# Max-pooling into two lanes: one maximum for two gathered tiles, and the list of long rows kept in memory

### What does this kernel compute?

```python
h = input @ weight
out = jnp.maximum(adj @ h + bias, 0.0)
# _graph_pool: for every node the maximum of out over its neighbours
masked = jnp.where(adj_blk[:, :, None] != 0, out[None, :, :], neg)
return (None, jnp.max(masked, axis=1))
```

### Which lines change?

The maximum of a turn now has two gathered tiles as input and two lanes as output: lane 0 (new, zeroed) and `pooled`, which lie side by side in the arena. After each stretch one operation merges lane 0 into `pooled`, and GpSimd waits for the merge before it scatters. Lane 0 takes the place where the list of long rows lay, so the list goes to memory; two row numbers are loaded at the start, and one word more for each row opened. The part of x that was loaded during the loop had its place there too, so all of x is loaded after the second merge.

```diff
-        LIST_END = 16
-        rows_list = view(0, 16384, I32)[0:1, :]
+        lanes = view(0, 32768, F32).rearrange("p (l i f) -> p l i f", l=2, f=F)
+        lane0 = lanes[:, 0]
...
+        long_ids = control[0:1, 3, 0:4]
...
@@ SyncE
-            sp.dma_start(rows_list[:, 0:N - HEAD * P], rows_flip[0:T - HEAD, :]).then_inc(sem("rows_in"), 16)
+            sp.dma_start(long_dram[:, 0:N - HEAD * P], rows_flip[0:T - HEAD, :]).then_inc(sem("rows_in"), 16)
             sp.wait_ge(sem("rows_in"), 16)
-            sp.dma_start(rows_list[:, bass.ds(far, HEAD * P)], rows_flip[T - HEAD:T, :]).then_inc(sem("rows_in"), 16)
+            sp.dma_start(long_dram[:, bass.ds(far, HEAD * P)], rows_flip[T - HEAD:T, :]).then_inc(sem("rows_in"), 16)
+            sp.wait_ge(sem("rows_in"), 32)
+            sp.dma_start(long_ids[:, 0:2], long_dram[:, 0:2]).then_inc(sem("rows_in"), 16)
...
-            sp.dma_start(xr[LIST_END:P], x_rows[LIST_END:P]).then_inc(sem("xr_in"), 16)
+            long_rows = sp.value_load(control[0:1, 1, 1:2], min_val=0, max_val=N)
+            with sp.If(long_rows > 2):
+                with sp.Fori(2, long_rows) as n:
+                    wait_reg(sp, sem("column"), n)
+                    sp.dma_start(long_ids[:, bass.ds(n & 3, 1)], long_dram[:, bass.ds(n, 1)]).then_inc(sem("rows_in"), 16)
+            sp.wait_ge(sem("listed"), LISTED["all_max"])
+            sp.dma_start(xr, x_rows).then_inc(sem("xr_in"), 16)
             sp.wait_ge(sem("pool_put"), 16 * T)
             sp.dma_start(pooled, pool_dram.rearrange("(i q) f -> q i f", q=P)).then_inc(sem("pooled_in"), 16)
-            sp.wait_ge(sem("pooled"), 1)
-            sp.dma_start(xr[0:LIST_END], x_rows[0:LIST_END]).then_inc(sem("xr_in"), 16)
@@ GpSimd
-            wait_reg(pool, sem("used"), far * BODY + SLOTS)
+            pool.wait_ge(sem("listed"), LISTED["far_max"])
...
-            wait_reg(pool, sem("used"), rounds * BODY + SLOTS)
+            pool.wait_ge(sem("listed"), LISTED["all_max"])
@@ ScalarE
-            act.wait_ge(sem("rows_in"), 32)
+            act.wait_ge(sem("rows_in"), 48)
...
-                    n = act.value_load(rows_list[:, bass.ds(r, 1)], min_val=0, max_val=N - 1)
+                    wait_reg(act, sem("rows_in"), r * 16 + 32) if not isinstance(r, int) else None
+                    n = act.value_load(long_ids[:, bass.ds(r & 3, 1)], min_val=0, max_val=N - 1)
@@ VectorE
+            c.up(nc.vector.memset(lane0[:, 0:T // 2, :], 0.0))
...
+            c.up(nc.vector.memset(lane0[:, T // 2:T, :], 0.0))
...
                     dve.wait_ge(sem(f"gathered{s % SLOTS}"), r * (BODY // SLOTS * 16) + s // SLOTS * 16 + 16)
-                    dve.wait_ge(sem("used"), r * BODY + SLOTS + s)
-                    nc.vector.tensor_tensor(tile(pooled, i), tile(pooled, i), gathered[:, s % SLOTS, :], ALU.max
-                                            ).then_inc(sem("used"), 1)
-                    if s % 2 == 1 and HALVES[s // 2] is not None:
+                    if s % 2 == 0:
+                        continue
+                    dve.wait_ge(sem("used"), r * BODY + SLOTS + s - 1)
+                    both = lanes[:, :, bass.ds(i, 1), :].rearrange("p l o f -> p (l o) f")
+                    nc.vector.tensor_tensor(both, both, gathered[:, s % SLOTS - 1:s % SLOTS + 1, :], ALU.max
+                                            ).then_inc(sem("used"), 2)
+                    if HALVES[s // 2] is not None:
...
+            dve.wait_ge(sem("used"), far * BODY + SLOTS)
+            nc.vector.tensor_tensor(pooled[:, 0:FAR, :], pooled[:, 0:FAR, :], lane0[:, 0:FAR, :], ALU.max
+                                    ).then_inc(sem("listed"), 1)
...
+            dve.wait_ge(sem("used"), rounds * BODY + SLOTS)
+            nc.vector.tensor_tensor(pooled[:, FAR:T, :], pooled[:, FAR:T, :], lane0[:, FAR:T, :], ALU.max
+                                    ).then_inc(sem("listed"), 1)
...
-            dve.wait_ge(sem("xr_in"), 32)
+            dve.wait_ge(sem("xr_in"), 16)
```

More of the change, by code:

```diff
@@ L105, in sb @@
             return ctx.enter_context(nc.sbuf_tensor(name, shape, dt))
-        LISTED = {x: k + 1 for k, x in enumerate(('member', 'pos', 'lists', 'turns', 'word_id', 'passed', 'flat', 'rows_flip', 'control'))}
+        LISTED = {x: k + 1 for k, x in enumerate(('member', 'pos', 'lists', 'turns', 'word_id', 'passed', 'flat', 'rows_flip', 'control', 'far_max', 'all_max'))}
         MADE = {x: k + 1 for k, x in enumerate(('ident', 'key_col', 'tri', 'ids', 'turn_of'))}
@@ L116, in build @@
         rows_dram = nc.dram_tensor("score_rows", (3, 2, HEADS, N), BF16).ap()
+        long_dram = nc.dram_tensor("long_rows", (1, N), I32).ap()
         list_dram = nc.dram_tensor("sorted_lists", (N, ROW), I32).ap()
@@ L1674, in _ @@
                 c.up(nc.vector.tensor_tensor(d, d, one, ALU.add, saturate=False))
-            dve.wait_ge(sem("xr_in"), 64)
+            dve.wait_ge(sem("xr_in"), 48)
             c.up(nc.vector.tensor_tensor(xr[:, HEAD:T, :], xr[:, HEAD:T, :], x1_far, ALU.add))
```

### What did one profiled run look like?

One profiled execution on the slowest core, in us unless ns is written; L12 is line 12 of the kernel. 1 busy time (PEld: TensorE's weight loads), 2 busy tenths in 40 slices (PEclk: granted clock), 3 DMA queues, 4 the chain that ended last, 5 costly groups with the idle time before them and its releaser, 6 DMA issues.

```text
span 1944.9 us, 32031 instructions
## 1 busy us (share of the span) xinstructions
PE 1321.6 (68%) x8487; PEld 864.1 (44%) x8487; DVE 1463.0 (75%) x3539; ACT 681.5 (35%) x1336; POOL 846.8 (44%) x909
## 2 busy tenths in 40 slices
PE   4799992045556555553687766449998897767777
PEld 3566661034445444452464444345555791111111
DVE  5899995168888888887678888872224627999998
ACT  3666620000000000000567777330000207777676
POOL 0000004277776777750056666400000306887855
PEclk9899995555555555555798889769998797988889
DMA  4899933042121111142113222300000300222211
GB/s 132 281 313 314 328 106 49 9 90 49 50 49 44 49 50 49 50 56 75 50 38 70 48 46 58 111 1 1 1 1 1 104 5 13 42 44 55 44 46 42
DMA packets 123048, 144.03 MB, mean 74 GB/s; under 512 B 20978, under 2 KB 106291, under 8 KB 122553
## 3 DMA queue, kind: packets, MB, share of 16 engines
q1 hardware_dynamic: 97120, 92.56, 15.2%
q0 software_dynamic: 25824, 50.18, 11.7%
HBM read 125.00 MB, written 17.66 MB: 73 GB/s over the span
## 4 chain that ended last, share of the span: by engine, by line
PE 31%; DVE 24%; issue 20%; POOL 8%; DVEq 8%; DMA 6%; ACT 1%; SPq 0%; ACTq 0%; POOLq 0%
PE ps L988 9%; PE ps L580 9%; POOL arena L659 4%; PE ps L1043 4%; PE ps L1155 3%; DVE arena L1790 3%; DVEq L1458 3%; PE ps L1003 3%; DVE arena L1836 3%; DMA arena<-unit_rows,arena 3%; DVE arena L1796 2%; DVE ps L1450 2%; POOL sorted_lists L615 2%; POOL small L722 1%; DVEq L1576 1%
## 5 line engine op out<-in xcount | busy, mean ns | idle before, releaser
L1043 PE MATMUL ps<-ident_bf,arena 128*128 128x128 bf16 x2272 | 267.2, 312 | 246.9 <-DVE small L1450 213.1
L1043 PEld LDWEIGHTS ps<-ident_bf,arena 128*128 128x128 bf16 x2272 | 230.1, 146 | 284.3 <-DVE small L1450 249.9
L638 POOL DMA_INDIRECT arena<-v_table,index_now x320 | 306.3, 957 | 99.2 <-issue 67.4
L1182 PE MATMUL ps<-arena 128*65 128x512 f32 x384 | 208.3, 669 | 45.8 <-DVE arena L1796 45.6
L988 PE MATMUL ps<-arena,adj 128*128 128x385 bf16 x1024 | 212.1, 330 | 9.8 <-DVEq L1239 9.8
L714 POOL DMA_INDIRECT arena<-head_rows,arena x144 | 178.5, 1239 | 63.5 <-issue 35.3
L659 POOL DMA_INDIRECT arena<-unit_rows,arena x144 | 139.2, 967 | 119.2 <-DVE arena L1603 43.0
L1280 DVE MAX8 arena<-ps 128x8 f32<-128x512 f32 x256 | 177.1, 692 | 9.7 <-PE ps L1003 6.9
L1450 DVE CUSTOM_DVE_ANT_0 ps<-arena,ps,small 128x2048 f32<-128x2048 f32 x71 | 167.2, 2355 | 17.1 <-issue 13.2
L1450 DVE CUSTOM_DVE_ANT_0 ps<-arena,ps 128x2048 f32<-128x2048 f32 x71 | 163.1, 2296 | 19.1 <-PE ps L1043 12.6
L580 PE MATMUL ps<-arena,adj 128*128 128x384 bf16 x1024 | 170.3, 328 | 6.8 <-DVEq L1702 6.8
(11 more groups left out here) (271 smaller groups left out, 2364.9 us busy)
## 6 DMA issues: line engine op xcount, KB each, us to landing
arena<-adj_t SPq DMA_DIRECT2D x128, 512.0 KB, 5.3
arena<-v_table,index_now POOLq DMA_INDIRECT x320, 2.5
x_rows<-arena SPq DMA_DIRECT2D x2, 2048.0 KB, 11.5
arena<-unit_rows,arena POOLq DMA_INDIRECT x144, 2.6
arena<-head_rows,arena POOLq DMA_INDIRECT x144, 3.2
head_rows<-arena SPq DMA_DIRECT2D x1, 2112.0 KB, 6.8
unit_rows<-arena SPq DMA_DIRECT2D x1, 2096.0 KB, 6.6
v_table<-arena POOLq DMA_DIRECT2D x32, 64.0 KB, 4.8
```

Source lines behind the costliest of these rows:

```text
L638: pool.indirect_dma_start(gathered[:, s % SLOTS, :], None, table, bass.IndirectOffsetOnAxis(index_now[:, s:s + 1].bitcast(U32), 0)).then_i ...
L1043: ins = nc.tensor.matmul(ps[:, 4 * half + t // 4, (t % 4) * P:(t % 4 + 1) * P], column[:, tt:tt + 1].to_broadcast([P, P]), ident_bf[:], st ...
L1182: ins = nc.tensor.matmul(ps[0:FH + 1, 4 + b * 2 + h, :], cp[:, t, h, :], work3[w][:, h, :], start=(t == 0), stop=(t == T - 1))
```

### How long did it take before?

| what | value |
|---|---|
| median of 3 runs | 1949.18 us (1947.85 to 1949.65) |
| profiled execution, time | 1946.48 us |
| profiled execution, span | 1944.9 us |
| VectorE busy | 1463.0 us (75%) |
| TensorE busy | 1321.6 us (68%) |
| GpSimd busy | 846.8 us (44%) |
| maxima of the loop (line 1461), 320 | 93.6 us, 293 ns each |
| halves of long rows (line 1450), 2 x 71 | 167.2 and 163.1 us |
| gathers of the loop (line 638), 320 | 306.3 us, 957 ns each |
| waits of GpSimd ahead of those gathers | 99.2 us, of which 30.3 us until a maximum |

### What happened to the run time?

Change in run time: -0.61%.

| | before | after |
|---|---|---|
| median of 20 runs | 1950.36 us (1947.85 to 1964.41) | 1940.55 us (1935.38 to 1951.72) |
| ratio | | 0.9939, 95% interval 0.992 to 0.9958 |
| profiled execution, time / span | 1946.48 / 1944.9 us | 1951.72 / 1950.1 us |
| from the first gather of the loop to the addition of x | 494.7 us | 482.7 us |
| from there to the end of the span | 1056.5 us | 1072.7 us |

What follows compares the result with a forecast made beforehand. VectorE paced the pooling loop, with GpSimd close behind and limiting it after fusion. 10 + 4 + 4.4 - 4.5 - 1.5 = 12.4 us, perhaps 1.5 more from stalls: about 14 us, giving 1935.5 us, range 1928 to 1944.

Steps and rivals of the forecast that it cites:

- GpSimd would cap the gain of the loop: Pooling loop: GpSimd's gathers set 20.5 us a round, so the 20 rounds give about 10 us, not 30 to 48.
- What VectorE would need alone: Pooling loop: with the fused maximum at 0.42 us, VectorE alone would come to about 19 us a round.
- Rounds and stretch ends give 14 us, with 1.5 us more from short stalls: Pooling loop: about 10 us from 20 rounds, 2 us at each stretch's end, perhaps 1.5 us from GpSimd's few stalls.
- Merges cost 4.5 us: After each stretch: merging lane 0 costs VectorE 2.8 and 1.7 us, for 2560 and 1536 columns.
- One more transfer for the list costs 1.5 us: Before the first long row: the list's additional transfer delays it 2.5 us, of which 1.5 us is charged.
- The word per row: Opening rows: asked 6.5 us ahead, arrives under 3; if it takes 8, 71 rows cost 106 us; slower kernel 0.05.
- The zero fills fall into waits: Zeroing for the new lane: the fills fall into waits; no cost was charged in the sum.
- The wait for x, 4.4 us, goes: End of pooling: VectorE's 4.46 us wait for the last part of x vanishes, as x is sent two rows earlier.

### Why was the prediction right, and which sizes were off?

**The main cause.** Before, VectorE set the pace of the pooling loop; fusing two maxima of 0.61 us into one of 0.42 us took it off that place, and GpSimd's gathers hold the loop now. With only the fusion undone (both maxima again into one tile, merges and loads left as changed) the stretch from the first gather to the addition of x took 493.6 us against 482.7: the fusion is worth 10.9 of the 12.0 us measured there. Two gathers fewer in a round saved 50.3 us in the changed kernel and 0.3 us in the kernel before, so the new limit is GpSimd's issue of gathers, 1.25 us each.

**GpSimd would cap the gain of the loop: right.** The prediction read 5.12 us for four gathers, 20.5 us a round, against VectorE's 21.0. The changed kernel ran at 20.56 us a round in the first stretch (394.71 to 579.75 us, 9 rounds) and 20.5 in the second (613.01 to 838.53 us, 11 rounds).

**What VectorE would need alone: mis-sized, without effect.** About 19 us a round was forecast. With two gathers fewer, a long half and its turn followed the last after 2.71 us where it had been 3.05, and two turns in a row took 1.08 us where they had taken 2.10. The same place in the next round came 17.72 us later (441.64 to 459.36 us there), with one wait of 0.31 us for a gather in it. The price of the operation itself was right: 0.42 us estimated, 422 ns measured. But fewer instructions also closed the gaps of 0.22 and 0.67 us between them. The Trainium skill, on the page "VectorE: DVE Perf Modes", section "The TRN2 errata — SBUF-src ops pay a fixed extra latency per instruction", has (N+151)/0.96 ns for an fp32 addition of N columns, which is 291, 424, 1757 and 2824 ns for the four sizes of the maximum here. The traces agree: 291, 422, 1752 and 2822 ns. By that rule the fusion saves only the fixed part once; the gaps came on top.

**Rounds and stretch ends give 14 us, with 1.5 us more from short stalls: measured 13.45.** But it lay elsewhere. The first stretch gave 8.65 us, for it also began without the 1792 KB of x that the kernel before loaded at 397 us: gathers issued in the loop's first 10 us landed after up to 5.7 us before, and after 2.5 us in the changed kernel. With the fusion undone and the load of x left moved, the first stretch was still 2.2 us shorter than before. The second gave 4.80 where 7.5 was forecast. Its last gathers, empty places of the list in which all 128 partitions read one and the same row, landed 7.4 us after their issue. Before, the last gather took 6.7 us to land and VectorE was late enough to hide it: after 405 us no maximum waited for a gather. In the changed kernel the last ones waited. With the empty places pointing to different rows the landing fell to 2.5 us and the stretch by 7.9 us in all. This is a cost of the old kernel that the faster VectorE laid open.

**Merges cost 4.5 us: too low, measured 6.0.** The merges took the 2.82 and 1.75 us forecast. But the first one stands behind the last half of a long row, and the second stretch begins only after the scatters. The kernel before started to scatter 0.86 us after its last maximum (589.81 to 590.67); the changed one does 5.46 us after it (582.32 to 587.78), for GpSimd waits for a half of 2.4 us that has nothing to do with the tiles. A merge placed ahead of that half was not tried.

**One more transfer for the list costs 1.5 us: measured nothing.** The first long half started at 401.04 us, before at 401.17. The two writes now go to memory and occupied SyncE's queue for 0.37 and 0.33 us, where writing into one partition took 0.98 and 0.82; that pays for the third transfer, which occupied it for 0.26. The word per row, the forecast's strongest way to a slower kernel, never held ScalarE: all its waits to open a column ended with TensorE's masks, but for the first.

**The zero fills fall into waits: not the second one.** It takes 1.77 us on VectorE ahead of the signal that frees the slots. GpSimd idled 1.34 us ahead of the first gather where it had idled 0.98, so the loop starts 0.36 us later. The same 1.33 to 1.34 us stand in all six executions with the fill, and 0.98 us in both without it.

**The wait for x, 4.4 us, goes: right.** It went whole. With 16 partitions of x loaded late again, a wait of 7.72 us stood in the same place and the stretch took 7.4 us more.

**The sum.** The forecast of 14 us stands against 12.0 measured on the stretch: 13.45 + 4.54 - 6.01, with nothing for the list. The list's 1.5 us, charged and not paid, and the 1.5 us too little for the merges cancel, which is luck. At the addition of x 11 us were left in these two executions, since the loop starts 1.02 us later; 0.36 us of that is the zero fill, and the rest is no more than the start varies between executions. The forecast of 1935.5 us compares with a median of 1940.55, and with 1938.9 for the 13 executions without the long scatter.

### What carries over to other kernels?

When two engines are within 3% of each other, price the second before the first is made faster: of about 3.3 us a round that VectorE gained here, 0.5 could be kept. Count what an operation does for its neighbours: fusing two saves dispatch gaps and address registers as well as its fixed cost, and a merge put behind unrelated work makes its consumer wait for both. A gather whose empty places all point to one row is slow just where the list runs out; it stays hidden until the consumer is fast. And before a time is put down to a change, look for a race elsewhere: here 0.1 us in the order of two instructions far behind the change goes with 12 us.

### What did the runs show of the hardware?

- A gather of 128 rows of 512 bytes lands 2.5 us after its issue (the median). Where all partitions read the same row, in the last gathers of the loop, it took 6.7 us before and 7.4 us after, 5.9 to 7.3 us in four variants, and 2.5 us again once the rows differed. The Trainium skill, on the page "DMA: Bandwidth & Descriptors", section "Anatomy of one DMA — SWDGE (gpsimd) path", gives about 2.0 + bytes / 436e3 in us, an estimate of 2.15 us for these 64 KB; the trace has 2.5 us for different rows. Its moving part would be 0.15 us, so the 5 us of the shared row are no matter of bytes.
- A second address named by a register costs VectorE 0.11 us in a pair of short operations: 0.72 us for two tiles, 0.61 for the same tile twice.
- The two groups of times go with one instruction. All five profiled executions in the upper group of their kernel (the changed kernel and the runs with two maxima for two lanes, two maxima into one tile, fewer gathers in the kernel before, and x late) have one scatter of `attended` rows of 18.7 to 18.8 us; in the three others (the kernel before, fewer gathers in the changed kernel, spread rows) the longest takes 1.45 us. In the changed kernel it is the last of twenty, and VectorE has just begun an addition on `adj`, which takes 17.9 us in all eight executions:

```profile
1238.70 17.91 DVE L1694 TENSOR_TENSOR adj<-adj,ident 128x3968 fp8e4<-128x3968 fp8e4 x1 [2.44 <-issue]
1238.72 0.73 SPq L435 DMA_DIRECT2D arena<-x_rows  x1
1238.77 18.77 POOL L699 DMA_INDIRECT attended_rows<-arena,control  x1 [0.30 <-issue]
```

  The same place in the kernel before, where the scatter comes first:

```profile
1247.61 0.97 POOL L691 DMA_INDIRECT attended_rows<-arena,control  x1 [0.30 <-issue]
1247.68 17.92 DVE L1674 TENSOR_TENSOR adj<-adj,ident 128x3968 fp8e4<-128x3968 fp8e4 x1 [2.57 <-issue]
1247.96 0.80 SPq L427 DMA_DIRECT2D arena<-x_rows  x1
```

  In all five executions with the long scatter VectorE's addition starts 0.06 to 0.13 us before the scatter, and the scatter ends 0.93 to 0.94 us after the addition ends, which is about what a scatter takes by itself (0.97 us). In the three without, the addition starts 0.04, 0.08 and 1.34 us after the scatter. So the scatter is held for as long as VectorE's instruction runs if that one comes first, and not if it comes second. SyncE issues its load of the far rows of x at the same moment, 0.02 to 0.08 us before the long scatters, but it is not what they wait for: it has landed 11.5 to 12.5 us before they end, in the four executions where its landing is known. Eight executions out of eight fit; no run moved the addition to prove it.
